# Two projections of gathered edge features: split matmuls replaced by full-precision ones

**Trace summary.** The page is one execution under the profiler, slowest core; times in us unless marked ns, Lnnn a source line. Parts: engine busy times, 40 slices in busy tenths (PEclk is TensorE's granted clock), DMA queues, the critical chain, the costliest instruction groups (busy, mean ns, idle before and its releaser), DMA issues.

```text
span 414.3 us, 5408 instructions
## 1 busy us (share of the span) xinstructions
PE 395.5 (95%) x1977; PEld 331.4 (80%) x1977; DVE 282.4 (68%) x802; ACT 129.0 (31%) x321; POOL 96.9 (23%) x88
## 2 busy tenths in 40 slices
PE   6999999999999999999999999999999999997846
PEld 5788876989878988887889878878899788894536
DVE  4979674757876685479327865792378657778883
ACT  3542323232131334433213344222134432213310
POOL 2010002114500532023225250321353205033000
PEclk9899999999999999999999999999999999999877
DMA  6900000000002300000232032003310420000202
GB/s 223 341 2 0 2 2 0 2 0 2 1 25 78 101 2 1 0 2 1 78 101 78 0 103 103 0 2 101 103 51 1 104 101 2 0 2 0 101 1 101
DMA packets 15532, 19.81 MB, mean 48 GB/s; under 512 B 1809, under 2 KB 9361, under 8 KB 15506
## 3 DMA queue, kind: packets, MB, share of 16 engines
q1 hardware_dynamic: 13410, 14.16, 10.1%
q0 software_dynamic: 1664, 5.25, 4.5%
q10 hardware_dynamic: 432, 0.07, 0.1%
HBM read 11.08 MB, written 8.39 MB: 47 GB/s over the span
## 4 chain that ended last, share of the span: by engine, by line
PE 87%; DVE 6%; issue 2%; DMA 2%; ACT 2%; POOL 1%; SPq 0%; DVEq 0%; POOLq 0%
PE bank L452 24%; PE bank L454 23%; PE bank L453 23%; PE bank L709 2%; PE bank L617 2%; PE bank L734 2%; DMA A<-in_adj 2%; PE bank L547 1%; PE bank L477 1%; POOL norm L343 1%; PE bank L673 1%; PE bank L685 1%; PE bank L772 1%; PE bank L721 1%; DVE lr L1155 1%
## 5 line engine op out<-in xcount | busy, mean ns | idle before, releaser
L1152 DVE TENSOR_TENSOR X<-bank,X 128x128 f32<-128x128 f32 (+2 forms) x96 | 35.9, 376 | 51.2 <-ACT B2h L871 29.8
L452 PE MATMUL bank<-Zh,Vh 128*128 128x384 f32 x192 | 66.1, 344 | 0.5 <-DVE B2l L1152 0.5
L454 PE MATMUL bank<-Zh,Vl 128*128 128x384 f32 x192 | 64.6, 337 | 0.0
L453 PE MATMUL bank<-Zl,Vh 128*128 128x384 f32 x192 | 64.6, 336 | 0.0
L887 ACT ACTIVATE Vh<-bank 128x512 fp32r<-128x512 f32 x48 | 28.3, 598 | 87.8 <-PE bank L454 87.3
L452 PE MATMUL bank<-MT_hi,x0h 128*128 128x512 f32 x128 | 52.1, 407 | 0.0
L454 PE MATMUL bank<-MT_hi,x0l 128*128 128x512 f32 x128 | 50.8, 397 | 0.0
L453 PE MATMUL bank<-MT_lo,x0h 128*128 128x512 f32 x128 | 50.6, 395 | 0.0
L1152 DVE TENSOR_TENSOR Vl<-bank,Vh 128x512 fp32r<-128x512 f32 x32 | 22.0, 688 | 36.2 <-ACT Vh L887 36.2
L452 PEld LDWEIGHTS bank<-Zh,Vh 128*128 128x128 f32 x192 | 36.1, 188 | 4.3 <-DVE B2l L1152 3.0
L361 POOL TENSOR_TENSOR X<-X,TB 128x512 f32<-128x512 f32 x16 | 22.7, 1450 | 66.5 <-DVE B2l L1152 66.5
(11 more groups left out here) (272 smaller groups left out, 794.9 us busy)
## 6 DMA issues: line engine op xcount, KB each, us to landing
X<-in_x SPq DMA_DIRECT2D x4, 1024.0 KB, 9.3
x_rows<-X SPq DMA_DIRECT2D x12, 256.0 KB, 2.3
out<-X SPq DMA_DIRECT2D x3, 1024.0 KB, 4.4
A<-in_adj SPq DMA_DIRECT2D x4, 256.0 KB, 6.4
y_rows<-yf SPq DMA_DIRECT2D x2, 512.0 KB
out<-X SPq DMA_DIRECT2D x1, 512.0 KB, 2.8
out<-X SPq DMA_DIRECT2D x2, 256.0 KB, 2.7
rows<-x_rows,gidx POOLq DMA_INDIRECT x12, 3.5
```

The lines of the kernel that those rows point to most:

```text
L452: pe.matmul(o, ah, bh, start=start, stop=False)
L453: pe.matmul(o, ah, bl, start=False, stop=False)
L454: return pe.matmul(o, al, bh, start=False, stop=stop)
L1152: return dve.tensor_tensor(o, x_, y_, op)
```

**Old kernel.**

- time, median of 3 runs: 412.88 us (412.68 to 413.27)
- the profiled execution's own time: 416.08 us
- its span, first to last instruction: 414.3 us
- TensorE matmul busy: 395.5 us (95%), 1977 instructions
- TensorE weight load busy: 331.4 us (80%)
- VectorE busy: 282.4 us (68%), 802 instructions
- ScalarE busy: 129.0 us (31%), 321 instructions
- GpSimd busy: 96.9 us (23%)
- mean granted TensorE clock: 0.979 of full speed
- chain that ended last, by engine: PE 87%, DVE 6%, issue 2%, DMA 2%, ACT 2%, POOL 1%

**Task.**

```python
h = jnp.maximum(_layernorm(x), 0.0)
Xq = (h @ W_lin.T).reshape(bt, n, heads, dh)
Xv = (h @ W_val.T).reshape(bt, n, heads, dh)
e = einsum("behd,hd->beh", leaky_relu(Xq[:, src] + Xq[:, dst], 0.2), a)
e = e + log(A0[src, dst] + EPS)
attn = softmax of e over the edges that share a src
Y = segment_sum(attn[..., None] * Xv[:, dst], src, num_segments=n)
out = x + Y @ W_out.T
```

**Patch.** The three middle groups (the second layer of groups 0, 1 and 2) now project as the last group does: ScalarE evicts the gathered features once, in fp32, into yf, and `project` issues one fp32 matmul for each weight. yf is the tile that later holds the edge sums on their way to DRAM. The low part of the features is no longer made on VectorE, and the split weights linh, linl, valh and vall with their copies in the setup are gone. The order of the other work is kept.

```diff
@@ tiles
-        linh, linl, valh, vall = [sb(n, [P, D], F32R) for n in ("linh", "linl", "valh", "vall")]
@@ TensorE, project(g, p, last)
-                if last:
-                    pe.wait_ge(S.g_hi, g * GB + (2 * p + 2))
-                    pe.matmul(ub[:, :], linf[:, :], ends_f[:, 2 * p:2 * p + 2, 0:E], start=True, stop=True).then_inc(S.u_mm, 1)
-                    pe.matmul(qb[:, :], valf[:, :], ends_f[:, 2 * p:2 * p + 2, E:2 * E], start=True, stop=True).then_inc(S.q_mm, 1)
-                else:
-                    pe.wait_ge(S.g_lo, g * GB + (2 * p + 2))
-                    product(ub[:, :], linh[:, :], linl[:, :], Gh[:, :, 0:E], Gl[:, :, 0:E], True, True).then_inc(S.u_mm, 1)
-                    product(qb[:, :], valh[:, :], vall[:, :], Gh[:, :, E:2 * E], Gl[:, :, E:2 * E], True, True).then_inc(S.q_mm, 1)
+                pe.wait_ge(S.g_hi, g * GB + (2 * p + 2))
+                given = ends_f[:, 2 * p:2 * p + 2, :] if last else yf[:, :, :]
+                pe.matmul(ub[:, :], linf[:, :], given[:, :, 0:E], start=True, stop=True).then_inc(S.u_mm, 1)
+                pe.matmul(qb[:, :], valf[:, :], given[:, :, E:2 * E], start=True, stop=True).then_inc(S.q_mm, 1)
@@ ScalarE, gather(g, b, last)
-                copy(ends_f[:, b, :] if last else Gh[:, b % 2, :], gather_bank(b, last)).then_inc(S.g_hi, 1)
+                copy(ends_f[:, b, :] if last else yf[:, b % 2, :], gather_bank(b, last)).then_inc(S.g_hi, 1)
@@ ScalarE, setup
-                for i, pair in enumerate(((linh, linf), (valh, valf))):
-                    for m3 in pair:
-                        copy(m3[:, :], PZ[0][:, part(i)]).then_inc(S.w_hi, 1)
+                for i, m3 in enumerate((linf, valf)):
+                    copy(m3[:, :], PZ[0][:, part(i)]).then_inc(S.w_hi, 1)
@@ VectorE
-            def gather(g, b):
-                dve.wait_ge(S.g_hi, g * GB + (b + 1))
-                low(Gl[:, b % 2, :], gather_bank(b, False), Gh[:, b % 2, :]).then_inc(S.g_lo, 1)
@@ VectorE, setup
-                dve.wait_ge(S.w_hi, 4)
-                for i, (lo_, hi_) in enumerate(((linl, linh), (vall, valh))):
-                    low(lo_[:, :], PZ[0][:, part(i)], hi_[:, :])
+                dve.wait_ge(S.w_hi, 2)
                 dve.tensor_copy(outf[:, :], PZ[0][:, part(2)]).then_inc(S.w_lo, 1)
@@ VectorE, body(g, last)
                 blocks(g, 1, 3, 4)
-                gather(l, 0)
-                gather(l, 1)
                 powers(g, 3, 0, 2)
                 leaky(l, 0)
...
-                gather(l, 2)
-                gather(l, 3)
```

More of the change, by code:

```diff
@@ L183, in gnn_two_layers @@
             x0_lo v_mm v_hi v_lo z_mm z_hi z_lo a1_mm a1_sum c_hi c_lo a2_mm a2_out ln2_step ln2_var ln2_std
-            h_t h_relu h_sum g_mm g_hi g_lo u_mm u_t u_lr q_mm q_cp e_mm soft_step e_shift e_exp att_full
+            h_t h_relu h_sum g_mm g_hi u_mm u_t u_lr q_mm q_cp e_mm soft_step e_shift e_exp att_full
             att_hi attn_ready bc_mm av_m av_f y_out y_stored y_added yidx_step yidx_done y_mm y_hi y_lo s_mm s_out stored
```

**Forecast.** TensorE was taken to bound the kernel where the change acts; its +2.8 to +4.0 us, less 0.3 to 0.5 us credited for VectorE, gave about +3.2 us, 416.1 us, range 414.4 to 417.4 us.

**Outcome.** Run time went up by 0.74%.

The changed kernel took 416.68 us (median of 5 runs, 415.33 to 417.87); the kernel before, beside it, 413.27 us (412.68 to 414.33). The ratio is 1.0074, 95% interval 1.0053 to 1.0094, so it is 2.2 to 3.9 us slower. A median also depends on how many executions ran at which mean granted TensorE clock: the kernel before, in a measurement of 21 executions, took 412.8 us on average at 0.987 to 0.988 and 414.2 us at 0.983, and of the changed kernel's five executions two were at 0.988 and three at 0.983 to 0.984.

The account below looks back on a forecast made before the run.

Parts of the forecast that it names:

- The bound: Middle stretch, 150 to 200 us: TensorE bounds, busy 49.93 of 50 us at full granted clock, VectorE only 33.65.
- The price of a full-precision matmul: Six middle-group projection pairs: 0.93 us a matmul, 1.86 us a pair against 1.39 us split; +0.47 us a pair, +2.8 us.
- The change of precision: Into and, by assumption, out of each middle-group pair: 0.33 instead of 0.23 us; up to 0.2 us a pair, +1.2 us.
- VectorE's credit: 12 middle-group evictions (8.2 us) and small setup copies removed: 0.3 to 0.5 us gained through fewer small stalls.
- The strongest way to the other side: VectorE's 8.2 us delayed TensorE through hidden small waits; half back against +2.8 us gives about 411.6 us; faster 5%.
- The sum: Whole kernel: TensorE's +2.8 to +4.0 us less VectorE's 0.3 to 0.5 us, about +3.2 us, 416.1 us.

**Why the prediction was right on the time and only half right on the way.**

The kernel became slower because TensorE sets the pace where the two projections run, and a full-precision matmul of 512 columns holds it for 0.86 us where the three split passes held it for 0.70 us: +0.16 us each, 0.32 us for a pair of projections, 1.9 us for the six pairs. With this half of the change alone, the evictions kept on VectorE, the kernel took 415.17 us beside 413.19 us, ratio 1.0045 (1.0029 to 1.0060), 1.9 us. This is the main cause, and it is shown three ways: pair by pair in the traces, by the half alone, and by issuing each projection twice (0.87 us for one more in full precision, 0.705 us for one more split product).

- The bound. That TensorE has no slack in the middle and VectorE has, was right. From 150 to 200 us TensorE was busy 49.93 us before and 49.91 us after.
- The price of a full-precision matmul. The prediction took 0.93 us, the distance between the two full-precision matmuls in the last group of the kernel before. In the middle groups it was 0.86 us. In the last group TensorE had stood 0.78 us waiting ahead of the first of them, and that one's first record is 667 ns long where the others have 592 ns; the price carried a start-up that the middle groups do not pay. This term was forecast at +0.47 us a pair and measured +0.32.
- The Trainium skill, "FP8 and Floating Point Precision", section "TensorE Precision Notes", says that true FP32 takes four passes through the array. The trace agrees in size, as 0.86 us is 3.7 times the 0.233 us of one split pass; it has two records for such a matmul, so the four passes are not seen one by one.
- The change of precision. The prediction added up to 0.2 us a pair for going from split passes to full precision and back, 1.2 us in all, from a 0.33 us step ahead of the score matmuls. This step failed: the full-precision matmul starts 0.23 us behind the split pass ahead of it, the usual distance, and behind the pair there is nothing either: the 2.18 us from the start of the split pass ahead to that of the second one behind are 0.23 for that pass, 1.72 for the pair and 0.23 for the first pass behind. The 0.33 us step stands ahead of another matmul, with weights of 16 columns; it is still there after the change (0.32 us), and it did not carry over to the projections.
- VectorE's credit. 0.3 to 0.5 us were credited for 8.2 us less on VectorE. With the evictions left out and the split passes kept the kernel took 414.01 us beside 413.19 us, ratio 1.0011 (0.9997 to 1.0025): nothing gained, and the stretches with the pairs took as long as before (37.01 and 36.96 us against 36.98 and 36.97). The setup copies that are gone moved nothing either: from the transpose at 28.36 us to the one at 63.61 us TensorE took 35.25 us in both traces. The strongest way to the other side, small waits for VectorE hidden in the pipelined records, fell with it. With every split product issued twice, the second copy, which has nothing left to wait for, cost 0.705 us, as much as the first.
- What was not foreseen. In the third group TensorE waited once more, 0.95 us in the changed kernel's trace and 0.82 us in a second one. VectorE, in its fixed order, waited for the last fetch of second-layer rows, and an eviction that TensorE needs came behind that. The pairs' 1.9 us and this wait make 2.7 to 2.9 us, inside both intervals measured for the change (2.2 to 3.9 us and 1.3 to 3.4 us).
- The sum. 2.8 to 4.0 us less 0.3 to 0.5 us was forecast, where 1.9 us and some 0.9 us of a wait were found. The time was right by luck: two prices that were too high stood in for a wait that was missing. The measured medians flatter it too, since they mix executions at two mean granted clocks. Measured a second time, and averaged over executions of equal granted clock, the changed kernel took 416.85 us against 414.51 us (at 0.983 to 0.984) and 415.56 us against 413.22 us (at 0.986 to 0.988), 2.3 us more at either.

What stays open is whether that wait belongs to the change. It was 0.82 and 0.95 us in two traces of the changed kernel, 0.54 us with only the evictions gone (there for two earlier fetches of the four), 0.27 and 0.39 us in two traces with the evictions put back, and absent in the kernel before. But it was absent too in the kernel that has no evictions and issues each full-precision projection twice, so it does not follow the missing evictions each time. The last fetch was issued at the same point of TensorE's order in all of them, and in the kernel before, the changed one and the one with the evictions put back VectorE was ready for its rows 4.2 us after the issue. So a VectorE that comes there earlier is not the reason. What differs is the landing: 3.7 us after the issue in the kernel before, 5.0 and 5.1 us in the changed one, 4.5 and 4.6 us with the evictions put back, 3.5 us with each full-precision projection issued twice. Late landings are not the change's alone: in the kernel before, the third of the four fetches took 4.3 us, and no wait for it is recorded. Whether the change lengthens that fetch, or single executions differ by so much, was not settled, and with it the part of the change's cost above 1.9 us. By the 2.3 us at equal granted clock that part is about 0.4 us.

**What to carry to other kernels.**

When one engine is full and the rest are not, price a swap on that engine alone: three split passes of 512 columns cost 0.70 us and one full-precision matmul 0.86 us, and 8 us of evictions given back elsewhere did not pay for 0.16 us twelve times. Take the price of an instruction from start-to-start distances in a stretch where the engine runs without a wait, and read across to the second instruction behind, because a first one can wait inside its record. Before two profiles are compared by their spans, align them at fixed points of one engine's order: here the start differed by 1.8 us and the last group by 1.5 us, together more than the change. Before two medians are compared, look whether their executions had the same mean granted clock.

**What the runs showed of the hardware.**

- A full-precision matmul is put down as two records of 592 ns, and 0.86 us from one start to the next, twice in a row and without a gap to split passes on either side, at the full granted clock of 2.4 GHz.
- A split fp32r pass of 512 columns took 0.233 us at the same clock, three of them 0.70 us, so the full-precision matmul costs 23% more than the three. The Trainium skill, "TensorE: Matmul & The Clock Gate", section "Wait — 56ns, not 53.3ns?", gives 215.7 ns from start to start for a matmul of 512 columns at this clock; four of these, an estimate from that page, are 0.863 us, with which the measured 0.86 us agrees. The split pass is 8% longer than that figure, and there the measurement decides.
- The last indirect fetch of rows in the third group, issued at the same point of the program, landed 3.5 to 3.7 us after its issue in three traces, 4.2 to 4.6 us in three and 5.0 to 5.1 us in the two of the changed kernel: no wait on TensorE at the one end, almost 1 us at the other.
